# Masked attention: three pieces per projection stored once by batch, repeated by the loads, with the values projected between the first maxima

## The edit

Only three pieces of queries and three of keys are stored, in the order of batches (48 stores of 128 KB; the keys' by GpSimd, the queries' by SP), and a load of a quad repeats a piece into its groups: three transfers for `QA`, three for `KA` and one for the mask row, with rows of 2,048 elements that lie together in DRAM. `QA` and `KA` are allocated in the projection block, which loads quads 0 to 7 as their batch is stored. Weight loads, layer norm, weight turning and projection are one block without barriers between them. The values are projected in the attention block, one tile after every second maximum matmul of the first two quads. The rest of the sublayer is as before.

```diff
-def attend_heads(k, name, pairs, q_rows, k_rows, V, O, woT, bo, mask_row=None):
+def attend_heads(k, name, QA, KA, load_quad, loaded, V, WvT, O, woT, bo):
...
                 pe.wait_ge(exp_done, n - 1)
+            else:
+                pe.wait_ge(v_kept, NT)
...
         @block.tensor
         def _(pe):
-            pe.wait_ge(ones_in, 16 * (1 + (mask_row is not None)))
             for Q in range(LEAD):
                 for n in range(16):
                     pe_max(pe, Q, n)
+                    if n % 2:
+                        value_tile(pe, (Q * 16 + n) // 2, WvT, pst, v_made, v_kept, k.CTXT)
                 pe_turn_max(pe, Q)
...
+        def act_values(act, t):
+            act.wait_ge(v_made, t + 1)
+            act.copy(V[:, t, :, 0:HD], pst[:, t % 2, 0:D].rearrange("p (h e) -> p h e", h=H)).then_inc(v_kept, 1)
...
         @block.scalar
         def _(act):
             act.preload_act_table(ACT.Exp)
+            for t in range(NT):
+                act_values(act, t)
             for Q in range(NQ):
...
-def store_rows(sp, rows, pairs, which, c, tokens, piece, stored):
-
-    for r, pair in enumerate(pairs):
-        dst = rows[r, :, c * P // HD:(c + 1) * P // HD, tokens].rearrange("d h n -> h d n")
-        sp.dma_start(dst, piece(pair[which])).then_inc(stored, 16)
...
-    qd = nc.dram_tensor("m_q_rows", (len(PAIRS), HD, H, N), BF16, kind="Internal").ap()
...
+    qd = nc.dram_tensor("m_q_rows", (PIECES, HD, B, H, S), BF16, kind="Internal").ap()
+    kd = nc.dram_tensor("m_k_rows", (PIECES, HD, B, H, S), BF16, kind="Internal").ap()
+    names = ("Wk", "Wq", "Wv", "Wo")
...
+        def load_quad(sp, Q):
+            b, heads = Q // 4, slice(Q % 4 * HQ, (Q % 4 + 1) * HQ)
+            piece_rows = lambda rows, p: rows[p, :, b, heads, :].rearrange("d h n -> d (h n)").unsqueeze(0)
+            flat = lambda dst: dst.rearrange("p h n -> p (h n)")
+            arrived = loaded[Q % 8]
+            for first, count, p in ((0, 3, 0), (3, 2, 1), (5, 1, 2)):
+                rows = slice(first * HD, (first + count) * HD)
+                sp.dma_start(flat(QA[rows, b % 2, heads, :]),
+                             piece_rows(qd, p).broadcast_to([count, HD, HQ * S])).then_inc(arrived, 16)
+                sp.dma_start(flat(KA[rows, b % 2, heads, :]),
+                             kd[0:count, :, b, heads, :].rearrange("r d h n -> (r d) (h n)")).then_inc(arrived, 16)
+            sp.dma_start(KA[PR:SR, b % 2, heads, :],
+                         mask_row[:, b, :].unsqueeze(1).broadcast_to([1, HQ, S])).then_inc(arrived, 16)
+
+        STEPS = 2 * NC * NG
+        where = lambda n: (n // NC % 2, n % NC, n // (2 * NC))
...
+            def store_rows(eng, which, b, stored):
+                eng.wait_ge(split, 4 * b + 2 * which + 2)
+                for c in range(NC):
+                    for p in range(PIECES):
+                        dst = (kd, qd)[which][p, :, b, c * P // HD:(c + 1) * P // HD, :].rearrange("d h n -> h d n")
+                        eng.dma_start(dst, pieces[:, which, b % 2, p, c, :]).then_inc(stored[b], 16)
+
+            def rows_stored(sp, b):
+                sp.wait_ge(k_stored[b], 16 * NC * PIECES)
+                sp.wait_ge(q_stored[b], 16 * NC * PIECES)
 
             @block.sync
             def _(sp):
                 sp.dma_start(mask[:], mask_v.partition_broadcast(P)).then_inc(mask_in, 16)
-                for which, dst in ((0, qd), (1, kd)):
-                    for c in range(NC):
-                        for half in range(2):
-                            tokens = slice(half * N // 2, (half + 1) * N // 2)
-                            sp.wait_ge(split, (which * NC + c) * NG + (half + 1) * NG // 2)
-                            store_rows(sp, dst, PAIRS, which, c, tokens,
-                                       lambda n: pieces[:, n, which, c, tokens], stored)
-                sp.wait_ge(stored, 16 * 2 * NC * 2 * len(PAIRS))
+                for w in names:
+                    sp.dma_start(W[w][:], inp["L2_xattn_" + w].rearrange("(j p) d -> p j d", p=P)).then_inc(w_in, 16)
+                sp.dma_start(bo[:], inp["L2_xattn_bo"].rearrange("(a d) -> a d", a=1).partition_broadcast(P)
+                             ).then_inc(bo_in, 16)
+                store_rows(sp, 1, 0, q_stored)
+                rows_stored(sp, 0)
+                sp.wait_ge(row_ready, 1)
+                load_quad(sp, 0)
+                store_rows(sp, 1, 1, q_stored)
+                for Q in (1, 2, 3):
+                    load_quad(sp, Q)
+                store_rows(sp, 1, 2, q_stored)
+                rows_stored(sp, 1)
+                for Q in (4, 5):
+                    load_quad(sp, Q)
+                store_rows(sp, 1, 3, q_stored)
+                for Q in (6, 7):
+                    load_quad(sp, Q)
+                for b in (2, 3):
+                    rows_stored(sp, b)
+                sp.wait_ge(bo_in, 16)
+                sp.wait_ge(ones_in, 32)
 
             @block.gpsimd
             def _(pool):
-                pool.wait_ge(keep_ready, 1)
-                for g in range(NG):
...
+                pool.memset(ones[:], 1.0).then_inc(ones_made, 1)
+                pool.wait_ge(ones_made, 1)
+                everywhere = lambda rows: ones[0:rows, :].unsqueeze(1).broadcast_to([rows, 2 * H, S])
+                pool.dma_start(KA[SR:R, :, :, :].rearrange("p b h t -> p (b h) t"), everywhere(2)).then_inc(ones_in, 16)
+                pool.dma_start(QA[PR:SR, :, :, :].rearrange("p b h t -> p (b h) t"), everywhere(1)).then_inc(ones_in, 16)
+                for b in range(B):
+                    store_rows(pool, 0, b, k_stored)
+                pool.wait_ge(made, STEPS - 2)
+                pool.memset(V[:, :, :, HD:W17], 1.0).then_inc(ones_made, 1)
+                pool.wait_ge(ones_made, 2)
...
+            def pe_project(pe, n):
+                which, c, b = where(n)
+                cols = slice(b * GN, (b + 1) * GN)
+                pe.wait_ge(w_kept, which + 1)
                 if n >= 4:
                     pe.wait_ge(rest_made, n - 3)
+                if which:
+                    pe.wait_ge(xn_copied, NC * (b + 1))
+                else:
+                    pe.wait_ge(masked, NC * (b + 1))
                 for d in range(NC):
-                    ins = pe.matmul(ps[:, n % 4, :], WT[w][:, d, c * P:(c + 1) * P],
-                                    src[:, d, g * GN:(g + 1) * GN], start=d == 0, stop=d == NC - 1)
+                    ins = pe.matmul(ps[:, n % 4, :], WT[names[which]][:, d, c * P:(c + 1) * P],
+                                    (kept_ctx, k.XNT)[which][:, d, cols], start=d == 0, stop=d == NC - 1)
                 ins.then_inc(made, 1)
 
             @block.tensor
             def _(pe):
-
-                for n in range(STEPS // 2):
-                    project(pe, n)
-                for t in range(NT // 2):
-                    value_tile(pe, t, WT["Wv"], pvv, v_made, v_kept, k.CTXT)
-                pe.wait_ge(masked, NG + 1)
-                for n in range(STEPS // 2, STEPS):
-                    project(pe, n)
-                for t in range(NT // 2, NT):
-                    value_tile(pe, t, WT["Wv"], pvv, v_made, v_kept, k.CTXT)
+                pe_weight(pe, 0)
+                pe_weight(pe, 1)
+                pe_rows(pe, 0)
+                for n in range(STEPS):
+                    pe_project(pe, n)
+                    if n in (1, 3, 5):
+                        pe_rows(pe, (n + 1) // 2)
+                    if n in (7, 9):
+                        pe_weight(pe, (n - 3) // 2)
+
...
             @block.scalar
             def _(act):
...
+                act.preload_act_table(ACT.Sqrt)
+                act.wait_ge(var_ready, 1)
+                act.activation(root, var, ACT.Sqrt).then_inc(root_ready, 1)
+                act_weight(act, 0)
+                act_weight(act, 1)
+                act_rows(act, 0)
                 for n in range(STEPS):
-                    which, c, g = where(n)
+                    which, c, b = where(n)
                     act.wait_ge(made, n + 1)
-
-                    act.copy(pieces[:, 0, which, c, g * GN:(g + 1) * GN], ps[:, n % 4, :]).then_inc(high, 1)
+                    if b >= 2:
+                        act.wait_ge((k_stored, q_stored)[which][b - 2], 16 * NC * PIECES)
+                    act.copy(pieces[:, which, b % 2, 0, c, :], ps[:, n % 4, :]).then_inc(high, 1)
                     if n >= 1:
...
+                        act_middle(act, n - 1)
+                    if n in (1, 3, 5):
+                        act_rows(act, (n + 1) // 2)
+                    if n in (7, 9):
+                        act_weight(act, (n - 3) // 2)
+                act_middle(act, STEPS - 1)
...
+            def dve_masked(v, b):
+                cols = slice(b * GN, (b + 1) * GN)
+                if b == 0:
+                    v.wait_ge(mask_in, 16)
+                for c in range(NC):
```

(155 more changed lines are left out.)

7 lines of the change are left out of this document (3 added, 4 removed).

## The computation

```python
q = split_heads(layernorm(x) @ Wq.T); k = split_heads(ctx @ Wk.T); v = split_heads(ctx @ Wv.T)
energy = einsum('bhqd,bhkd->bhqk', q, k)
energy = where(mask == 0, 1e-20, energy)
x = x + softmax(energy / sqrt(16), axis=3) @ v @ Wo.T + bo
```

## The kernel as it stood

| what | before |
|---|---|
| median of three executions (lowest to highest) | 2153.92 us (2152.56 to 2157.11) |
| the profiled execution | 2151.34 us |
| span of its trace | 2149.6 us |
| PE / PE weight load busy | 1624.2 us (76%) / 991.7 us (46%) |
| VectorE (DVE) / ScalarE (ACT) / GpSimd (POOL) busy | 1088.7 / 685.7 / 391.5 us |
| DMA packets, MB | 109051, 109.48 MB |
| queue of the engines' own DMA (hardware) / GpSimd's (software) | 99184 packets, 90.37 MB / 9776 packets, 17.93 MB |
| stores of the projection block | 24 of queries and 24 of keys, 256 KB each |
| loads of the attention | 16 into `m_QA` and 16 into `m_KA`, 384 KB each |

### One profiled run, no edit

How to read it: one execution, slowest core, us unless ns; L and a number is a source line. 1 busy time by engine, 2 the same in 40 slices (tenths; PEclk the granted TensorE clock), 3 DMA queues, 4 the chain that set the end, 5 groups by cost and what they waited for, 6 DMA issues and landing times. The chain is left out here.

```text
span 2149.6 us, 23921 instructions
## 1 busy us (share of the span) xinstructions
PE 1624.2 (76%) x7999; PEld 991.7 (46%) x8004; DVE 1088.7 (51%) x1979; ACT 685.7 (32%) x1178; POOL 391.5 (18%) x402
## 2 busy tenths in 40 slices
PE   4799359678887269999572999957998753069997
PEld 3799328552223236665440222335555533046665
DVE  3799656469993431112642888734222465720011
ACT  2111250226774542222240466524222321012221
POOL 2343030122000044111412000000000520023332
PEclk7999779888999579999895899988999885579999
DMA  4000100000001711111347121020000306004441
GB/s 140 1 1 1 42 0 0 23 1 1 1 1 26 250 42 46 44 44 39 89 159 199 31 60 45 2 54 1 1 0 0 103 20 177 0 23 115 117 117 20
DMA packets 109051, 109.48 MB, mean 51 GB/s; under 512 B 35393, under 2 KB 90497, under 8 KB 108705
## 3 DMA queue, kind: packets, MB, share of 16 engines
q1 hardware_dynamic: 99184, 90.37, 13.9%
q0 software_dynamic: 9776, 17.93, 3.7%
HBM read 79.67 MB, written 28.31 MB: 50 GB/s over the span
## 5 line engine op out<-in xcount | busy, mean ns | idle before, releaser
L861 ACT ACTIVATE m_PT<-m_pst 128x1024 f32<-128x1024 f32 x128 | 127.8, 1023 | 123.0 <-PE m_pst L802 123.0
L886 DVE TENSOR_REDUCE m_m<-m_ring 128x1 f32<-128x512 f32 x256 | 157.2, 680 | 16.5 <-PE m_ring L755 14.3
L1157 DVE TENSOR_REDUCE r_mx<-r_ring 128x2 f32<-128x1024 f32 x128 | 151.6, 1217 | 11.3 <-PE r_ring L1035 8.8
L1133 ACT ACTIVATE r_PT<-r_pst 128x512 f32<-128x512 f32 x256 | 136.1, 606 | 66.5 <-PE r_pst L1081 66.4
L755 PE MATMUL m_ring<-m_KA,m_QA 97*128 97x512 bf16 x256 | 95.2, 421 | 55.6 <-DMA m_QA<-m_ones 45.7
L3138 DVE TENSOR_TENSOR ee_y<-ee_py,e_b 128x256 f32<-128x256 f32 x32 | 13.6, 424 | 217.8 <-PE ee_py L3080 217.8
L2277 DVE TENSOR_TENSOR ce_av<-ce_gl,ce_pu 128x512 f32<-128x512 f32 x40 | 27.5, 687 | 182.7 <-ACT ce_gl L2245 182.7
L3070 PE MATMUL ee_ps<-ee_xgT,e_W 128*128 128x512 f32 x256 | 113.1, 600 | 0.9 <-ACT ee_xgT L3108 0.9
L3080 PE MATMUL ee_py<-e_W,ee_hid 128*128 128x256 f32 x512 | 112.6, 381 | 1.2 <-ACT ee_hid L3116 0.8
L3080 PEld LDWEIGHTS ee_py<-e_W,ee_hid 128*128 128x128 f32 x512 | 96.6, 190 | 16.4 <-issue 1.8
L2647 POOL COPY s_qT<-XNT 128x256 f32 x16 | 6.3, 396 | 517.0 <-DMA s_beta<-in_L_xattn_beta_dram 517.0
(11 more groups left out here) (671 smaller groups left out, 3335.3 us busy)
## 6 DMA issues: line engine op xcount, KB each, us to landing
e_W<-in_L_ffn_W_dram SPq DMA_DIRECT2D x16, 1024.0 KB, 9.0
m_q_rows<-m_pieces SPq DMA_DIRECT2D x24, 256.0 KB
m_k_rows<-m_pieces SPq DMA_DIRECT2D x24, 256.0 KB
m_QA<-m_q_rows SPq DMA_DIRECT2D x16, 384.0 KB
m_KA<-m_k_rows SPq DMA_DIRECT2D x16, 384.0 KB
c_results_by_slot<-ce_ys SPq DMA_DIRECT2D x40, 128.0 KB, 1.7
c_Wg<-in_L_ffn_Wg_dram SPq DMA_DIRECT2D x1, 4096.0 KB, 14.8
c_Wu<-in_L_ffn_Wu_dram SPq DMA_DIRECT2D x1, 4096.0 KB, 25.1
```

What stands on the lines that cost most here:

```text
L861: act.activation(PT[:, p, j, :, :].rearrange("p a s -> p (a s)"), pst[:, n % 2, :], ACT.Exp, scale=0.25).then_inc(exp_done, 1)
L886: v.tensor_reduce(m[:, Q % 2, n % 4, n // 4:n // 4 + 1], bank(at), AX.X, ALU.max).then_inc(ring_free, 1)
L1133: act.activation(PT[:, kc, j, :], pst[:, n % 3, :], ACT.Exp, scale=0.25).then_inc(exp_done, 1)
L1157: v.tensor_reduce(mx[:, Q % 2, qt, 2 * pair:2 * pair + 2], ring[:, at % 2, :, :], AX.X, ALU.max).then_inc(place_free, 1)
```

## On the chip

About level: a run takes 0.29% less time than it did.

The changed kernel takes 2146.93 us (median of 20 executions, 2143.64 to 2150.75) against 2152.43 us before, a ratio of 0.9971 with a 95% interval of 0.9963 to 0.9979: faster by 5.5 us, 0.3%. The profiled execution spans 2144.0 us.

A forecast was written before the change was run, and what follows sets the result against it. Before the first maximum the kernel was taken to be bound by transfers, not by an engine; 27 us gained there less about 13 us lost on value tiles gave net about 14 us, so 2139 us, range 2118 to 2153.

The forecast's parts named there:

- 27 us gained before the first maximum: Projections to first maximum: halved stores and loads under the projections bring the first maximum to about 1140 instead of 1167.8 us.
- 13 us lost on the value tiles behind it: Lead: 16 value tiles, hidden by no other work, cost 11 to 20 us, about 13 with most at low clock.
- the time for SP's issue and for the transfers under it: Projection block: SP issues 80 transfers in 35 to 60 us from about 1083, overlapping 65 us for 12.6 MB at 193 GB/s.
- the last loads need not land before the block ends: End of projection block: last quad loads may still be in flight, supporting a first maximum at about 1140 us.
- The strongest way to be slower: SP's issue and 1 KB store packets hold the block until 1155, all value tiles at 1.2 GHz: 2162 us; slower overall 0.08.
- under-priced, at 0.70 or 1.22 us: Lead: price of a value tile, from two 128x256 fp32 matmuls read as the two clock levels; 11 to 20 us in all.
- the place: Between projections and first maximum, where PE stood idle for 45.7 us until 1167.8; the gain was expected there.
- the direction: Whole kernel: faster by over 0.2% with chance 0.83, within 0.2% 0.09, slower 0.08.
- the loop keeps its work: Steady loop of the heads, behind the lead: its work stays the same, no gain or loss counted.

## Looking back

### Why the prediction was wrong

The prediction was 2139 us, 14 us faster: 27 us gained before the first maximum, 13 us lost on the value tiles behind it. The kernel became 5.5 us faster, a time within the range that was given. Both terms were off: counted from the start of the sublayer the first maximum came 5.9 us earlier, and what follows it took 0.3 us longer.

**The main cause.** The new loads of the first eight quads hold up the end of the projection block. SP must have issued them all before the block can end, and it issued without a break but one from 1091.5 to 1164.8 us, while every other engine had been idle since about 1123. With these loads moved behind the block, and nothing else changed but the order of SP's issues, the kernel took 2121.9 us and its first maximum came 27 us earlier (76.6 instead of 103.7 us after the sublayer's start): to have the loads in the block costs 25 us.

**Why the issue took so long.** Transfers that repeat a piece into three or two groups run on few of the 16 DMA engines. SP's queue backs up behind them, and so do the query stores that stand in it: six took 7.4 to 9.1 us instead of 3.8. Three runs show it together. With the query loads reading two or three pieces once, in the same number and size of transfers (the operand then holds other pieces than the sum needs), the loads, six stores among them, ran at 233 GB/s, against 103 to 162 in the changed kernel, the stores behind loads took 5.9, 4.9 and 3.7 us for six, and the kernel took 2128.3 us. With the shape of the repeated load kept, three or two blocks of 16 rows, but no byte read twice by a transfer (it reads other heads instead), it took 2148.9 us, as slow as the change. With the same bytes read as often, but by one transfer of 16 rows for each copy, it took 2136.5 us. So the shape of the transfer makes the queue stall, not the repeated bytes. With no store left in SP's queue the loads still ran at only 114 GB/s and a mean share of 0.35, and the kernel took 2137.3 us. That few engines are at work shows in the packets in flight there: 3 for 41% of the time and 2 for 18%, where the loads that read apart never had fewer than 7. The Trainium skill, page "DMA: Bandwidth & Descriptors", section "Why a DMA increments its semaphore by 16 and not by 1", states the rule: a transfer runs on the largest number of engines, up to 16, that divides the slowest dimension (other than 1) of both sides. By it the repeated loads run on 3, 2 and 16 engines and the loads copy by copy on 16, and these runs agree, with a share of 0.35 for loads that repeat against 0.94 for loads copy by copy.

Of the 25 us that the loads in the block cost, the shape explains the greater part: reading pieces apart alone gave 18.7 us. The two do not add up, and no run has both the loads behind the block and the other shape.

**The step that failed first** was the time for SP's issue and for the transfers under it. The prediction gave the issue 35 to 60 us from 1083, at issue times of the kernel before, let 12.6 MB move meanwhile at the 193 GB/s seen while its stores ran, and so came to a first maximum at about 1140. It took the rate and the issue time of one kind of transfer for another. SP began at 1091.5, 4.7 us later than assumed when both are counted from the sublayer's start, and needed 73.3 us instead of the 57 from 1083 to 1140: 29.1 us for the stores, 3.1 us of waiting and some 41 us for the 56 loads, 0.73 us each instead of the 0.44 of an unhindered one. The prediction also said that the last loads need not land before the block ends. That is right (65 GB/s still moved in the 5.4 us after the first maximum began), but they have to be issued, and a full queue makes issue as slow as landing. The strongest way to be slower that it named, SP's issue and the 1 KB store packets holding the block until 1155, had the place right. The packets did not hold it: the same stores went out in the run with the loads moved behind the block, and its first maximum came 27 us earlier.

**The second step that failed** was 13 us lost on value tiles, because nothing would hide them and PE would run most of the lead (from first maximum to first score) at 1.2 GHz. The lead grew by 2.3 us and the loop behind it shrank by 2.0. A tile was even under-priced, at 0.70 or 1.22 us: the rows with these times hold the two records of one fp32 matmul, and a tile has four, 1.03 us at the full clock and 1.91 at half in the trace after. Lines of the lead, of the kernel before and then of the changed one:

```profile
1168.41 9.65 DVE L886 TENSOR_REDUCE m_m<-m_ring 128x1 f32<-128x512 f32 x16 [12.30 <-PE m_ring L755]
```

```profile
1166.43 1.91 PE L1241 MATMUL m_pst<-m_WvT,CTXT 128*128 128x256 f32 x4
1168.13 1.06 PE L729 MATMUL m_ring<-m_KA,m_QA 97*128 97x512 bf16 x2
...
1172.09 0.60 PE L729 MATMUL m_ring<-m_KA,m_QA 97*128 97x512 bf16 x2
...
1172.52 1.03 PE L1241 MATMUL m_pst<-m_WvT,CTXT 128*128 128x256 f32 x4
1173.38 0.60 PE L729 MATMUL m_ring<-m_KA,m_QA 97*128 97x512 bf16 x2
```

The maxima alone are paced by VectorE, whose reductions come every 0.60 us (9.65 us for 16). At the full clock two maxima and a tile take 1.30 us on PE (from 1172.09 to 1173.38), hardly more than the 1.20 us of two reductions, so that a tile adds about 0.1 us. Only the first two of the sixteen tiles ran at half the clock, where two maxima and a tile took 2.5 us (from 1165.62 to 1168.13). With the tiles PE has hardly a gap (busy 5.38 of 5.40 us), and its clock rose 5.4 us after the first maximum instead of some 32 us. With the tiles put back into the projection block the lead was 2.3 us shorter, the loop 3.8 us longer, and the kernel took 2145.5 us.

**What was right:** the place, PE's wait before the first maximum; the direction; and that the loop keeps its work. From first to last score it took 223.1 us against 225.1. The 2.0 us fit the clock: the kernel before ran the first 8 us of its loop at 0.50, the changed one ran all of it at 1.00. In four further runs whose loop also ran at 1.00 throughout it took 223.1 to 223.2 us; with the tiles put back, where its first 12 us ran at 0.50, it took 226.9 us.

### What to carry to other kernels

Price a transfer by its shape, not only by its bytes and packets: look at the mean DMA share while such transfers run alone, and where it is far under 1 with the queue stalling, change the outermost dimension before anything else. Do not put loads for the next stage into a block in the same issue queue as the stores on which that block ends: the block cannot end before every transfer in that queue has been issued, and slow loads hold back the stores behind them. Independent matmuls put between matmuls that wait for a reduction can cost next to nothing: here they added 2.3 us to the lead, and the loop behind it, at the full clock from its start, was 2.0 us shorter than before.

### What the runs showed of the hardware

A stalled queue shows as idle everywhere else: for some 40 us all engines were at 0.00 busy, DMA at a share of 0.33 to 0.53, and only the lengths of SP's issues (0.42 us for a free load, 1.2 to 4.3 us for stalled issues) told what was waited for.

The stores of the kernel before moved a steady 204 GB/s at a share of 0.53 from 1118 to 1147 us, while a share of 1.06 (192 GB/s) was reached with its loads from 1156 to 1168; a share over 1 means that more than 16 packets were in flight on average. By the rule of the Trainium skill, page "DMA: Bandwidth & Descriptors", section "Why a DMA increments its semaphore by 16 and not by 1", the stores, whose outermost dimension in DRAM is 8 heads, would run on 8 engines. The trace agrees, with the share of 0.53 and with 8 or 9 packets in flight for 96% of that stretch, but no run here tried another order of them.

PE's clock stayed at 0.50 for 32 us while PE was busy 21.01 of 24.30 us and then 7.83 of 8.00 us in the kernel before, and rose, in the changed kernel, after 5.4 us in which it was busy 5.38 of 5.40. The Trainium skill, page "TensorE: Matmul & The Clock Gate", section "What's actually happening", says that the slow state is the default and that activity releases it. The traces agree: the clock was at 0.50 after PE's idle stretches of 45.7 us before and 55.5 us after, and rose while PE worked.
